# The stage between the two hops of a graph kernel: all node lots before the next product table, square sums on ScalarE, two table copies on VectorE, 64 early gathers instead of 40

## The chip, the cores and the metric

The kernel runs on one core of a Trainium2 chip. The metric is the device time of one execution in microseconds (us); lower is better. A core has TensorE (PE, with its weight loads as PEld), VectorE (DVE), ScalarE (ACT), GpSimd (POOL) and SyncE (SP), each with its own instruction queue, executed in order. They meet only through semaphores. DMAs are issued here by SP (block transfers) and POOL (indirect gathers).

## What is computed

A graph attention layer in two hops over 12500 nodes with 64 features and 212500 edges (the node's own edge among them), then a layer norm. The reference, cut to what matters:

```
def _hop(emb, head, tail, rel_e, W, N):
    a_input = jnp.concatenate([emb[head], emb[tail]], axis=-1)
    e = jnp.sum(a_input @ W * rel_e, axis=-1)
    e = jax.nn.leaky_relu(e, NEG_SLOPE)
    seg_max = jax.ops.segment_max(e, head, num_segments=N)
    ex = jnp.exp(e - seg_max[head])
    denom = jax.ops.segment_sum(ex, head, num_segments=N)
    alpha = ex / denom[head]
    agg = jax.ops.segment_sum(emb[tail] * alpha[:, None], head, num_segments=N)
    return agg + emb

for _ in range(2):
    emb = _hop(emb, head, tail, rel_e, W, N)
    norm = jnp.maximum(jnp.linalg.norm(emb, axis=-1, keepdims=True), 1e-12)
    emb = emb / norm
    res = 0.5 * res + emb
out = _layernorm(x + res, axis=-1)
```

## The kernel before

**Sorting.** A first part (up to line 628) sorts the edges by head and builds the first product table. The change doesn't touch it, but for the constant `EARLY`.

**A hop** is one block (lines 722 to 946). The edges lie in 55 groups of 32 chunks of 128. For each chunk POOL gathers the 128 tail rows from DRAM (`tab[hop]`) into `G` by one indirect DMA (L769). TensorE makes logits from the product table `PT`/`PTlo` (L784 to L787), VectorE reduces them against the gathered rows (L898); one group later the softmax weights come (ScalarE L849 to L862: the exponent, then each chunk's rows scaled into `wr`, which counts `sc_ok`), TensorE sums a chunk (L833), and VectorE folds it into `acc` (L939), 65 rows by 12672 columns. `G` holds two groups: from group 2 on, POOL waits before each eight gathers for `sc_ok` of the group two before (L766). The first `EARLY[hop]` gathers of groups 0 and 1 are issued ahead of the block by `gather_early` (L118), and the loop leaves them out (L761).

**Between the hops** stands a second block (lines 991 to 1219, `final` false). The 99 node blocks are 14 lots (NS) of 7 blocks (NG). It has two kinds of work:

- A lot: `rows` on TensorE transposes 7 blocks of `acc` into `psR` (waits for `nrow`, two buffers); `gather` on VectorE (L1156 to L1161) divides by the softmax sum and adds the node's old rows; `square` on ScalarE (L1079) squares them, `sum_up` on VectorE (L1166, L1167) sums the squares, `root` on ScalarE (L1083) and `unit` on VectorE (L1171, L1172) normalise the lot and count `e_new`. SP then writes the lot to `tab[1]` (L1002). When all 14 are written (`tabw`), POOL issues its early gathers of hop 1.
- The next product table, per lot: `turn` (TensorE, 7 transposes, L1041) and `turned_out` (ScalarE copy, L1109); `product` (L1051) and `high` (copy to bf16, L1113); `first_off` (L1057) subtracts the bf16 part, then `middle` copies twice (L1119 into `midn`, L1120 the upper half of `PT`); `second_off` (L1063) subtracts `midn`, and `low` copies the rest into `PTlo` (L1124), which counts `p_new`. `product` of lot g waits for `p_new` of lot g-2, as `psQ` has two buffers.

`table_work` writes the order out by hand for TensorE and ScalarE alike: turn 0, then for each t product t, turn t+1, second t-1, first t. It deals this list out among the lots (none for the first three, then one or two entries a lot); what is left follows the last lot. VectorE has none of the table. After the lots it zeroes `acc` for hop 1 (L1214), and mixes `res` (L1218), which SP writes back (L1011). The block ends when every engine is done, then hop 1's block starts. The last stage (after hop 1, `final` true) has lots too, with the squares summed on ScalarE by `square_sums` (L1090, seven instructions that also write their sum), and no table.

Of the kernel before, what the change touches and what calls it, by code (L numbers as in the profile page):

```python
# [6 lines left out]
def gnn_kernel(nc, x, src, dst, etype, rel, W, out):  # L7
# [41 lines left out]
    with ctx:  # L49
# [53 lines left out]
        EARLY = [24, 40]  # L103
# [18 lines left out]
        with ExitStack() as s0:  # L122
# [517 lines left out]
        n_tr, nrow, nsq, nsum, nroot, rooted, e_new, T_new, eT_new, m_new, m2_new, m3_new, hi_new, mid_new, p_new, tabw, n_out, y_out = (sem(n) for n in (  # L640
            "n_tr", "nrow", "nsq", "nsum", "nroot", "rooted", "e_new", "T_new", "eT_new", "m_new", "m2_new", "m3_new", "hi_new", "mid_new", "p_new", "tabw", "n_out", "y_out"))
# [23 lines left out]
        for hop in range(HOPS):  # L665
# [4 lines left out]
            with ExitStack() as s2:  # L670
# [166 lines left out]
                def _(act):  # L837
                    nc.scalar.copy(psI[:, 0:L], iota[:, :]).then_inc(cst, 1)
                    if not hop:
                        nc.scalar.copy(acc[:, :], zcol[0:V, 0:1].to_broadcast([V, WIDE])).then_inc(acc0, 1)  # L840
# [25 lines left out]
                def _(dve):  # L866
# [7 lines left out]
                    def step(g, p, k, logits, sums):  # L874
# [7 lines left out]
                        for u in range(CG):  # L882
# [40 lines left out]
                            for v in ((2 * (u - 14), 2 * (u - 14) + 1) if 14 <= u < 30 else ()):  # L923
                                if v == 0 and not hop and not reached(g, 2):
                                    dve.wait_ge(acc0, 1)
# [23 lines left out]
            with ExitStack() as s3:  # L949
# [23 lines left out]
                def table_work():  # L973
                    order = [("turn", 0)]
                    for t in range(NS + 1):
                        if t < NS:
                            order.append(("product", t))
                        if t + 1 < NS:
                            order.append(("turn", t + 1))
                        if t:  # L980
                            order.append(("second", t - 1))
                        if t < NS:
                            order.append(("first", t))
                    at = 0
                    for g in range(NS):
                        n = 0 if g < 3 else (1 if g % 3 == 0 else 2)
                        yield g, order[at:at + n]
                        at += n
                    yield NS, order[at:]
# [35 lines left out]
                def _(pe):  # L1025
# [18 lines left out]
                    def product(g):  # L1044
                        pe.wait_ge(eT_new, g + 1)
                        if g >= 2:
                            pe.wait_ge(p_new, g - 1)
                        flat = eTn[:, g % 2, :, :].rearrange("d k l -> d (k l)")
# [16 lines left out]
                    if final:  # L1065
                        for g in range(NS):
                            rows(g)
                    else:
                        for g, work in table_work():
                            if g < NS:  # L1070
                                rows(g)
                            for kind, t in work:
# [170 lines left out]
```

## Time and profile before

| | us |
|---|---|
| median of 3 runs | 5495.37 |
| the 3 runs | 5495.88, 5487.6, 5495.37 |
| span of the profiled execution | 5497.0 |

| engine | busy us | share of the span | instructions |
|---|---|---|---|
| PE | 3011.6 | 55% | 23513 |
| PEld | 2363.7 | 43% | 23525 |
| DVE | 4065.0 | 74% | 14407 |
| ACT | 1348.8 | 25% | 4964 |
| POOL | 3357.5 | 61% | 3535 |

The profiled execution is a single one; its span is 1.6 us above the median of the runs. Times are us from the span's start. A line number is that of the kernel before. A row of a timeline gives start, duration, engine, line, operation, what it writes and reads, how many are merged, and in brackets the idle time before it with what ended it. The shares of busy time are means over parts of the kernel with different limits; the stage that is changed is 126 of 5497 us long.

### The profile page before, as it was taken

To read this page: it belongs to the slowest core of one execution; us is meant where nothing else is said; L and a number is where in the kernel's file an instruction comes from. 1 tells how busy PE (TensorE), PEld (TensorE's weight loads), DVE (VectorE), ACT (ScalarE), POOL (GpSimd) and SP (SyncE) were. 2 spreads that over 40 slices of the span, in tenths; PEclk is the share of its full clock that TensorE was granted. 3 is DMA by queue.
4 is the path that set the end of the run, shared out by engine and by line. 5 is a ranking of instruction groups with operands and counts; after the bars stand their busy time and mean duration, and the time that the engine had idled before them with its cause. 6 is when DMAs were issued, how large, how long until landed. Compare 5 with 4: busy or idle time off the path is not lost. (4 is left out here: it accounts for less than half of the span.)

```text
span 5497.0 us, 102617 instructions
## 1 busy us (share of the span) xinstructions
PE 3011.6 (55%) x23513; PEld 2363.7 (43%) x23525; DVE 4065.0 (74%) x14407; ACT 1348.8 (25%) x4964; POOL 3357.5 (61%) x3535
## 2 busy tenths in 40 slices
PE   4331114565666666666665676665665666566562
PEld 1221013454544444455554445444444544444451
DVE  9999996677676777777676657767777676777777
ACT  3442222221212122121212432121211212121125
POOL 0000007777777777777777267777777777777770
PEclk9655556777777777777777667777776777777675
DMA  3000003222222222222222522222222222222223
GB/s 66 0 0 0 0 4 89 55 55 53 52 55 55 55 55 51 55 54 55 55 55 51 99 62 55 55 55 55 55 55 54 52 55 55 55 54 55 53 49 71
DMA packets 260902, 276.45 MB, mean 50 GB/s; under 512 B 166869, under 2 KB 175285, under 8 KB 260526
## 3 DMA queue, kind: packets, MB, share of 16 engines
q0 software_dynamic: 112640, 115.57, 10.8%
q1 hardware_dynamic: 147886, 157.55, 9.8%
q14 instruction: 346, 2.83, 0.2%
q8 instruction: 30, 0.49, 0.0%
HBM read 256.78 MB, written 16.09 MB: 50 GB/s over the span
## 5 line engine op out<-in xcount | busy, mean ns | idle before, releaser
L769 POOL DMA_INDIRECT G<-rows,ixs x3456 | 3281.7, 950 | 1072.1 <-issue 1023.2
L939 DVE SCALAR_TENSOR_TENSOR acc<-acc,aS,psY 65x128 f32 x3520 | 1206.4, 343 | 817.1 <-PE psY L833 557.9
L784 PE MATMUL psX<-PT,oht 128*128 x3532 | 946.6, 268 | 1182.8 <-DVE logit L898 1042.1
L833 PE MATMUL psY<-G,wr 128*65 128x128 f32 x7040 | 1287.4, 314 | 182.5 <-DVE acc L939 163.3
L898 DVE CUSTOM_DVE_ANT_0 junk<-psX,G 128x192 f32<-128x192 f32 x3520 | 1157.3, 346 | 221.9 <-DMA G<-rows,ixs 178.7
L784 PEld LDWEIGHTS psX<-PT,oht 128*128 128x128 bf16 x3532 | 410.4, 116 | 1476.5 <-issue 1462.3
L833 PEld LDWEIGHTS psY<-G,wr 128*65 128x65 f32 x7040 | 896.5, 163 | 272.9 <-issue 237.1
L787 PE MATMUL psX<-v2lo,oht 128*128 128x128 bf16 x3532 | 958.4, 271 | 0.0
L786 PE MATMUL psX<-v,oht 128*128 128x128 bf16 x3532 | 956.5, 271 | 0.0
L785 PE MATMUL psX<-PTlo,oht 128*128 x3532 | 934.7, 265 | 0.1
L862 ACT ACTIVATE wr<-G,wS 128x64 f32<-128x64 f32 x3520 | 862.9, 334 | 0.0
L849 ACT ACTIVATE arow<-dec 1x32 f32<-1x32 f32 x110 | 25.1, 228 | 2890.7 <-DVE dec L918 2890.7
L118 POOL DMA_INDIRECT G<-rows,ixs x64 | 69.8, 1091 | 927.6 <-DVE ixs L513 811.0
L888 DVE TENSOR_TENSOR G<-psI,offs 128x1024 f32<-128x1024 f32 x440 | 534.2, 1214 | 2.5
L787 PEld LDWEIGHTS psX<-v2lo,oht 128*128 128x128 bf16 x3532 | 445.4, 126 | 0.0
L785 PEld LDWEIGHTS psX<-PTlo,oht 128*128 128x128 bf16 x3532 | 414.4, 117 | 39.7
L786 PEld LDWEIGHTS psX<-v,oht 128*128 128x128 bf16 x3532 | 423.1, 120 | 0.0
L871 DVE TENSOR_SCALAR oht<-tb,tcol 128x1024 bf16<-128x1024 bf16 x444 | 235.4, 531 | 55.8 <-DVE G L888 17.9
L898 DVE DVE_READ_ACCUMULATOR2_ANT logit<- 128x1 f32 x3520 | 273.2, 78 | 0.0
L335 PE MATMUL psK<-identb,keys 128*128 128x128 bf16 x322 | 43.6, 311 | 406.1 <-DVEq L454 406.0
L409 DVE COPY_PREDICATED pay<-swap,pay 128x896 f32<-128x896 uint16 (+4 forms) x217 | 224.9, 1038 | 5.6 <-issue 0.4
L416 DVE COPY_PREDICATED pay<-swap,held 128x896 f32<-128x896 uint16 (+4 forms) x217 | 227.7, 1051 | 0.0
(176 smaller groups left out, 2281.2 us busy)
## 6 DMA issues: line engine op xcount, KB each, us to landing
tb<-types_lin SPq DMA_DIRECT2D x222, 512.0 KB
G<-rows,ixs POOLq DMA_INDIRECT x3520, 2.4
G<-rows SPq DMA_DIRECT2D x28, 224.0 KB, 4.7
res<-rows SPq DMA_DIRECT2D x28, 224.0 KB, 4.8
mt<-marks_d SPq DMA_DIRECT2D x110, 48.1 KB
rows<-G SPq DMA_DIRECT2D x2, 1568.0 KB, 12.4
rows<-G SPq DMA_DIRECT2D x14, 224.0 KB, 3.6
rows<-res SPq DMA_DIRECT2D x14, 224.0 KB, 4.3
```

Source lines behind the costliest of these rows:

```text
L416: last = nc.vector.copy_predicated(hi(pay), m, t)
L769: nc.gpsimd.indirect_dma_start(G[:, p, u, L:L + D], None, tab[hop], bass.IndirectOffsetOnAxis(ap=ixs[:, p, u:u + 1], axis=0)).then_inc(gat ...
L784: nc.tensor.matmul(x[:, 0:L], piece, PT[:, bass.ds(first, L)], start=True, stop=False)
L785: nc.tensor.matmul(x[:, 0:L], piece, PTlo[:, bass.ds(first, L)], start=False, stop=True)
L786: nc.tensor.matmul(x[:, L:2 * L], piece, v2[:, :], start=True, stop=False)
L787: nc.tensor.matmul(x[:, L:2 * L], piece, v2lo[:, :], start=False, stop=True).then_inc(x_ok, 1)
L833: nc.tensor.matmul(psY[:, v % 8, :], wr[:, v // 16, v % 16, :], G[:, pq, v, 0:L], start=True, stop=True).then_inc(y_ok, 1)
L862: nc.scalar.activation(wr[:, h, v % 16, 0:D], G[:, pq, v, L:L + D], ACT.Copy, scale=wS[:, pq, v:v + 1]).then_inc(sc_ok, 1)
L871: nc.vector.tensor_scalar(oht[:, piece, :, :].rearrange("t a e -> t (a e)"), tb[:, half, off:off + 8 * L], tcol[:, :], None, ALU.is_equal) ...
L888: link(nc.vector.tensor_tensor(G[:, p, u:u + 8, 0:L], psI[:, 0:L].unsqueeze(1).to_broadcast([L, 8, L]), offs[:, bass.ds(CG * g + u, 8)].un ...
L898: nc.vector.tensor_tensor_reduce(junk[:, u % 8, :], psX[:, u % 8, 0:L + D], G[:, p, u, :], 1.0, 0.0, ALU.mult, ALU.add, logit[:, p, u:u + ...
L939: nc.vector.scalar_tensor_tensor(spot, spot, aS[:, pq, v:v + 1], psY[:, v % 8, :], ALU.mult, ALU.add).then_inc(acc_ok, 1)
```

## The change

In the block between the hops: (a) TensorE and ScalarE run all 14 lots first, then the whole table list, instead of dealing the list out among the lots. (b) The squares of a lot are summed on ScalarE by `square_sums` (7 instructions), and VectorE's reduce L1166 goes; `sum_up` runs one lot and `unit` two lots behind `gather`. (c) Two of the five copies of a lot's table go from ScalarE to VectorE, after its mix: the upper half of `PT` (L1120) with a semaphore of its own, `top_new`, for which `product` also waits, and `PTlo` (L1124). (d) `acc` is zeroed for hop 1 by a ScalarE copy at the start of hop 1's block, as for hop 0, instead of the VectorE memset L1214. (e) All 64 gathers of groups 0 and 1 of hop 1 are early ones.

```diff
@@ -100,7 +100,7 @@
         ix_ok = sem("ix_ok")
         gath = [[sem(f"gath{p}{j}") for j in range(4)] for p in range(2)]
-        EARLY = [24, 40]
+        EARLY = [24, 2 * CG]
         spots = G[:, :, :, :].rearrange("l p u w -> l (p u) w")
@@ -637,8 +637,8 @@
         r_in = [sem(f"r_in{k}") for k in range(NB // 7)]
         mix_ok, mixw = sem("mix_ok"), sem("mixw")
         cen_ok, var_ok, eps_ok, dev_ok = (sem(n) for n in ("cen_ok", "var_ok", "eps_ok", "dev_ok"))
...
         hop_n = sem("hop_n")
         sp_turns = sem("sp_turns")
         pe_turns, dve_turns, pool_turns = sem("pe_turns"), sem("dve_turns"), sem("pool_turns")
@@ -836,8 +836,7 @@
                 @block.scalar
                 def _(act):
                     nc.scalar.copy(psI[:, 0:L], iota[:, :]).then_inc(cst, 1)
-                    if not hop:
-                        nc.scalar.copy(acc[:, :], zcol[0:V, 0:1].to_broadcast([V, WIDE])).then_inc(acc0, 1)
+                    nc.scalar.copy(acc[:, :], zcol[0:V, 0:1].to_broadcast([V, WIDE])).then_inc(acc0, 1)
                     def step(g, p, k, logits, sums):
                         if not sums:
@@ -921,8 +920,8 @@
                                 link(nc.vector.scalar_tensor_tensor(arg[:, :], mt[:, pq, L:2 * L], psL[0:CG, 192:193], mx[:, :], ALU.add, ALU.max))
                                 nc.vector.tensor_tensor(arg[:, :], lT[:, :], arg[:, :], ALU.subtract).then_inc(ar_ok, 1)
                             for v in ((2 * (u - 14), 2 * (u - 14) + 1) if 14 <= u < 30 else ()):
-                                if v == 0 and not hop and not reached(g, 2):
-                                    dve.wait_ge(acc0, 1)
+                                if v == 0 and not reached(g, 2):
+                                    dve.wait_ge(acc0, hop + 1)
                                 if v == 0:
                                     dve.wait_ge(ws_ok, G0 + q + 1)
                                     dve.wait_ge(fdl[pq], 16 * (hop * USES[pq] + kq + 1))
@@ -971,22 +970,16 @@
                 def table_work():
-                    order = [("turn", 0)]
+                    yield "turn", 0
                     for t in range(NS + 1):
                         if t < NS:
-                            order.append(("product", t))
+                            yield "product", t
                         if t + 1 < NS:
-                            order.append(("turn", t + 1))
+                            yield "turn", t + 1
                         if t:
-                            order.append(("second", t - 1))
+                            yield "second", t - 1
                         if t < NS:
-                            order.append(("first", t))
-                    at = 0
-                    for g in range(NS):
-                        n = 0 if g < 3 else (1 if g % 3 == 0 else 2)
-                        yield g, order[at:at + n]
-                        at += n
-                    yield NS, order[at:]
+                            yield "first", t
                 @block.sync
                 def _(sp):
@@ -1045,6 +1038,7 @@
                         pe.wait_ge(eT_new, g + 1)
                         if g >= 2:
                             pe.wait_ge(p_new, g - 1)
+                            pe.wait_ge(top_new, g - 1)
                         flat = eTn[:, g % 2, :, :].rearrange("d k l -> d (k l)")
                         both = wqp[:, :, :].rearrange("d a t -> d (a t)")
                         for w in halves:
@@ -1062,22 +1056,14 @@
                         for w in halves:
                             last = nc.tensor.matmul(psQ[0:T, g % 2, w], lessb[0:T, 0:T], midn[:, g % 2, w], start=False, stop=True, skip_group_check=True)
                         last.then_inc(m3_new, 1)
-                    if final:
-                        for g in range(NS):
-                            rows(g)
-                    else:
-                        for g, work in table_work():
-                            if g < NS:
-                                rows(g)
-                            for kind, t in work:
-                                {"turn": turn, "product": product, "first": first_off, "second": second_off}[kind](t)
+                    for g in range(NS):
+                        rows(g)
+                    if not final:
+                        for kind, t in table_work():
+                            {"turn": turn, "product": product, "first": first_off, "second": second_off}[kind](t)
                 @block.scalar
                 def _(act):
-                    def square(g):
-                        act.wait_ge(nsq, g + 1)
-                        nc.scalar.activation(tmp[:, g % 2, :, :], lot(g), ACT.Square).then_inc(nsum, 1)
-
                     def root(g):
                         act.wait_ge(nroot, hop * NS + g + 1)
                         nc.scalar.activation(st[:, 2, part(g)], st[:, 1, part(g)], ACT.Sqrt).then_inc(rooted, 1)
@@ -1087,7 +1073,7 @@
                         act.wait_ge(nsq, hop * NS + g + 1)
                         for k in range(NG):
                             b = g * NG + k
-                            last = nc.scalar.activation(tmp[:, 0, k, :], lot(g)[:, k, :], ACT.Square, accum_out=st[:, 3, b:b + 1])
+                            last = nc.scalar.activation(tmp[:, 0 if final else g % 2, k, :], lot(g)[:, k, :], ACT.Square, accum_out=st[:, 3, b:b + 1])
                         last.then_inc(nsum, 1)
                     def spread_sums(g):
@@ -1116,12 +1102,7 @@
                         act.wait_ge(m2_new, g + 1)
                         if g >= 2:
                             act.wait_ge(m3_new, g - 1)
-                        nc.scalar.copy(midn[:, g % 2, :], psQ[0:T, g % 2, 0:NG * L])
-                        nc.scalar.copy(PT[T:2 * T, cols(g)], psQ[T:2 * T, g % 2, 0:NG * L]).then_inc(mid_new, 1)
-
-                    def low(g):
-                        act.wait_ge(m3_new, g + 1)
-                        nc.scalar.copy(PTlo[0:T, cols(g)], psQ[0:T, g % 2, 0:NG * L]).then_inc(p_new, 1)
+                        nc.scalar.copy(midn[:, g % 2, :], psQ[0:T, g % 2, 0:NG * L]).then_inc(mid_new, 1)
                     if final:
                         for g in range(NS + 2):
@@ -1134,12 +1115,14 @@
                             if 0 <= g - 1 < NS:
                                 spread_sums(g - 1)
                     else:
-                        for g, work in table_work():
+                        for g in range(NS + 1):
                             if g < NS:
-                                square(g)
-                                root(g)
-                            for kind, t in work:
-                                {"turn": turned_out, "product": high, "first": middle, "second": low}[kind](t)
+                                square_sums(g)
+                            if g:
+                                root(g - 1)
+                        for kind, t in table_work():
+                            if kind != "second":
+                                {"turn": turned_out, "product": high, "first": middle}[kind](t)
                 @block.vector
                 def _(dve):
@@ -1162,8 +1145,6 @@
                     def sum_up(g):
                         dve.wait_ge(nsum, hop * NS + g + 1)
-                        if not final:
-                            link(nc.vector.tensor_reduce(st[:, 3, part(g)], tmp[:, g % 2, :, :], AX.X, ALU.add))
                         nc.vector.tensor_scalar(st[:, 1, part(g)], st[:, 3, part(g)], 1.0e-24, None, ALU.max).then_inc(nroot, 1)
                     def unit(g):
@@ -1203,19 +1184,23 @@
                             if 0 <= g - 2 < NS:
                                 normal(g - 2)
                     else:
-                        for g in range(NS + 1):
+                        for g in range(NS + 2):
                             if g < NS:
                                 gather(g)
-                            if g:
-                                unit(g - 1)
-                            if g < NS:
-                                sum_up(g)
-
-                        link(nc.vector.memset(acc[:, :], 0.0))
+                            if 0 <= g - 1 < NS:
+                                sum_up(g - 1)
+                            if g >= 2:
+                                unit(g - 2)
+
                         dve.wait_ge(e_new, NS)
                         for g in range(NS):
                             dve.wait_ge(r_in[g], 16)
                             nc.vector.scalar_tensor_tensor(res[:, part(g), :], res[:, part(g), :], 2.5, lot(g), ALU.mult, ALU.add).then_inc(mix_ok, 1)
+                        for g in range(NS):
+                            dve.wait_ge(m2_new, g + 1)
+                            nc.vector.tensor_copy(PT[T:2 * T, cols(g)], psQ[T:2 * T, g % 2, 0:NG * L]).then_inc(top_new, 1)
+                            dve.wait_ge(m3_new, g + 1)
+                            nc.vector.tensor_copy(PTlo[0:T, cols(g)], psQ[0:T, g % 2, 0:NG * L]).then_inc(p_new, 1)
                     hop_at["n"] = link.n
             hops.close()
```

## Rows read from the trace of the kernel before

**Rows 1.** Busy time of each engine by stretch: PE, PEld, DVE, ACT, POOL, PEclk, DMA share, GB/s.

```profile
3072.00:3198.00 126.00, 100.60 (x303) 45.87 (x308) 60.74 (x128) 73.50 (x100) 39.55 (x40) 0.53 0.59 113
3198.00:5419.00 2221.00, 1343.58 (x11169) 1086.81 (x11169) 1579.42 (x6410) 476.11 (x2100) 1632.28 (x1720) 0.72 0.23 56
```

**Rows 2.** Timeline of POOL, from the first early gather into hop 1's loop.

```profile
3134.18 0.94 POOL L118 DMA_INDIRECT G<-rows,ixs  x1 [97.76 <-DMA rows<-G]
...
3145.41 1.30 POOL L118 DMA_INDIRECT G<-rows,ixs  x1 [0.30 <-issue]
...
3198.51 0.94 POOL L769 DMA_INDIRECT G<-rows,ixs  x1 [12.90 <-POOLq L949]
...
3232.48 0.94 POOL L769 DMA_INDIRECT G<-rows,ixs  x1 [3.73 <-issue]
```

**Rows 3.** Timeline of ScalarE, hop 1's first instruction and first scalings.

```profile
3197.89 0.27 ACT L838 COPY psI<-iota 128x128 f32<-128x128 f32 x1 [0.28 <-PEq L949]
...
3229.70 3.92 ACT L862 ACTIVATE wr<-G,wS 128x64 f32<-128x64 f32 x16
```

**Rows 4.** Timeline of TensorE in the stage: a fast turn, one table cycle, the last product.

```profile
3096.86 0.93 PE L1041 MATMUL psEn<-ident,G 128*64 128x128 f32 x7
...
3140.19 3.32 PE L1051 MATMUL psQn<-eTn,wqp 64*128 64x512 f32 x4 [0.22 <-ACT PTlo L1124]
3143.44 1.70 PE L1041 MATMUL psEn<-ident,G 128*64 128x128 f32 x7
3145.07 0.95 PE L1063 MATMUL psQn<-midn,lessb 64*64 64x512 bf16 x2
...
3188.58 3.32 PE L1051 MATMUL psQn<-eTn,wqp 64*128 64x512 f32 x4 [0.22 <-ACT PTlo L1124]
```

**Rows 5.** Timeline of ScalarE's table copies in the stage, the last two of them at its end.

```profile
3146.06 0.90 ACT L1124 CAST PTlo<-psQn 64x896 bf16<-64x896 f32 x1
...
3194.77 0.90 ACT L1120 CAST PT<-psQn 64x896 bf16<-64x896 f32 x1
3196.71 0.90 ACT L1124 CAST PTlo<-psQn 64x896 bf16<-64x896 f32 x1 [1.04 <-PE psQn L1063]
```

**Rows 6.** Timeline of VectorE in the lots: one undisturbed lot, a stall, the last unit.

```profile
3080.34 0.16 DVE L1156 TENSOR_SCALAR st<-psR 128x7 f32<-128x7 f32 x1
...
3082.85 0.61 DVE L1166 TENSOR_REDUCE st<-tmp 128x7 f32<-128x448 f32 x1
...
3083.58 0.16 DVE L1156 TENSOR_SCALAR st<-psR 128x7 f32<-128x7 f32 x1
...
3093.77 0.17 DVE L1156 TENSOR_SCALAR st<-psR 128x7 f32<-128x7 f32 x1 [3.62 <-PE psR L1031]
...
3130.87 0.62 DVE L1172 TENSOR_TENSOR G<-G,st 128x448 f32<-128x448 f32 x1
```

**Rows 7.** Timeline of ScalarE in the last stage: first and last of seven square sums.

```profile
5428.02 0.26 ACT L1090 ACTIVATE tmp<-G 128x64 f32<-128x64 f32 x1 [1.07 <-DVE G L1161]
...
5429.61 0.19 ACT L1090 ACTIVATION_READ_ACCUMULATOR tmp<-G 128x1 f32 x1
```

**Rows 8.** Groups by line and shape: count | busy us, mean ns | idle us before.

```profile
L888 DVE TENSOR_TENSOR G<-psI,offs 128x1024 f32<-128x1024 f32 x440 | 534.2, 1214 | 2.5
...
L840 ACT COPY acc<-zcol 65x12672 f32<-65x12672 f32 x1 | 10.7, 10747 | 0.0
...
L1218 DVE SCALAR_TENSOR_TENSOR res<-res,G 128x448 f32<-128x448 f32 x14 | 7.6, 616 | 0.0
```

**Rows 9.** Timeline of SP in the stage: the issues of loads and table writes, merged.

```profile
3085.02 15.74 SPq L998 DMA_DIRECT2D res<-rows  x14
3100.80 31.08 SPq L1002 DMA_DIRECT2D rows<-G  x14
```

**Rows 10.** Two stretches of 5 us in the stage; PEclk is the third number from the end.

```profile
3095.00:3100.00 5.00, 3.79 (x27) 2.22 (x25) 4.35 (x11) 3.40 (x6) 0.00 (x0) 1.00 1.34 219
3185.00:3190.00 5.00, 4.45 (x12) 2.10 (x14) 0.00 (x0) 4.24 (x5) 0.61 (x1) 0.50 0.06 13
```

More of the change, by code:

```diff
@@ L639, in gnn_kernel @@
         cen_ok, var_ok, eps_ok, dev_ok = (sem(n) for n in ("cen_ok", "var_ok", "eps_ok", "dev_ok"))
-        n_tr, nrow, nsq, nsum, nroot, rooted, e_new, T_new, eT_new, m_new, m2_new, m3_new, hi_new, mid_new, p_new, tabw, n_out, y_out = (sem(n) for n in (
-            "n_tr", "nrow", "nsq", "nsum", "nroot", "rooted", "e_new", "T_new", "eT_new", "m_new", "m2_new", "m3_new", "hi_new", "mid_new", "p_new", "tabw", "n_out", "y_out"))
+        n_tr, nrow, nsq, nsum, nroot, rooted, e_new, top_new, T_new, eT_new, m_new, m2_new, m3_new, hi_new, mid_new, p_new, tabw, n_out, y_out = (sem(n) for n in (
+            "n_tr", "nrow", "nsq", "nsum", "nroot", "rooted", "e_new", "top_new", "T_new", "eT_new", "m_new", "m2_new", "m3_new", "hi_new", "mid_new", "p_new", "tabw", "n_out", "y_out"))
         hop_n = sem("hop_n")
```

## Prediction

> **What bounds the kernel now.** I read the stretches first, then each engine's timeline inside the short one. The table of stretches [rows 1] shows a stage of 126 us between the two hops and the 2221 us of the second hop behind it. In the hop POOL is busy 1632 us with 1720 gathers. One gather takes 0.94 us, and the next starts 0.30 us after its end, so each costs 1.25 us. That pace runs unbroken from the restart at 3232.48 to the last gather of the hop; 1696 gathers lie there, and nothing else in the hop is as full. The gathers bound the hop.
>
> What can the change move, then? Only the moment at which that unbroken run starts. POOL's own rows [rows 2] show three steps before it: 40 early gathers from 3134.18 on; 12.90 us idle (from 3185.6) until the stage ends; 24 gathers of groups 0 and 1 from 3198.51, and then 3.73 us idle to 3232.48. The gather of group 2 waits for `sc_ok` (L766), that is for eight scaled chunks of group 0. ScalarE's rows [rows 3] show the loop's first instruction at 3197.89 and the scaling at 3229.70. Eight of 16 scalings (3.92 us) end at 3231.7, 0.8 us before POOL restarts. So POOL restarts 34.6 us after the loop's start S = 3197.89, and it would with no gather left over: the consumers set it. The whole case is the new S.
>
> S is set by the table chain. In TensorE's timeline [rows 4] a lot is `product` 3.25 us (3140.19 to 3143.44), `turn` 1.63, `second_off`, `first_off`, and comes again after 6.91 us ((3188.58 - 3140.19) / 7), with 0.22 us idle before `product`. The link that closes the cycle is ScalarE's `low` (L1124) [rows 5]: it starts 0.99 us after `second_off` (3145.07 to 3146.06 in the same pattern), takes 0.90, and the product starts 0.14 later: 3.25 + 1.63 + 0.99 + 0.90 + 0.14 = 6.91. ScalarE's five copies take 4.5 us of the 6.91, so ScalarE as a whole isn't the bound; TensorE and this one copy are.
>
> **The lots.** Before, a lot costs VectorE 3.24 us when nothing stalls (3080.34 to 3083.58) [rows 6], and the last `unit` ends at 3131.5, because `rows` stands behind table work in TensorE's queue (the wait of 3.62 us for psR at 3093.77; 14 x 3.24 would be 45 us, it took 58). The change takes away the reduce at L1166, 0.65 us with its handover, and all table work from between. ScalarE gets seven square sums for one Square: from 5428.02 to 5429.80 in the final stage [rows 7], 1.78 us, plus 0.21 for the root: 2.0 us, less than VectorE's new 3.24 - 0.65 = 2.59, so they hide beside it. The new order (sum_up of g-1, unit of g-2) gives each root a whole lot to arrive in. Gather 3 starts about 3 x 0.65 us before 3083.58, at 3081.6; gather 13 ten lots on, at 3107.5, and ends at 3109.3. Its square sums end at 3111.1, its root at 3111.5, the last `unit` at 3112.9. That is 18.6 us earlier than now. The added waits are met: `rows(g)` waits for `nrow(g-2)` as before, with one 1.0 us job per 2.59.
>
> **The table, now all behind the lots.** ScalarE is free at 3111.5. Copy out 0.90 and handover: product 0 at 3112.6. Product 1 follows 5.95 us later (3.25 + 1.63, then the copy 0.90 and its handovers), at 3118.5. From there on the closing link is the `low` copy, now on VectorE. No row shows VectorE copying 896 f32 columns out of PSUM. Bounds: 0.90 us, what ScalarE needs [rows 5], and 1.21 us, VectorE's L888 with 1024 columns and PSUM (psI) among its sources [rows 8]. L888 is one column per 1.04 ns (1.07 us) and 0.15 more; 896 columns make 0.93 + 0.15 = 1.08, which I take, being the same engine and source. The cycle is then 6.91 + 0.18 = 7.09 us (6.91 to 7.22). (The Trainium skill, VectorE: DVE Perf Modes, section on the TRN2 errata, charges a copy from PSUM 120 cycles and one per column on VectorE against 172 on ScalarE's faster clock: 1.06 us against 0.89. The trace has 0.90 for the second. By it the cycle would be 7.07. That is a rule against moving these copies.) The other copy, `top`, is off the chain: VectorE has 7.09 us for two copies. The mix (L1218, 7.6 us [rows 8]) stands before them in its queue: from 3112.9 to 3120.6, and the first `low` is wanted at 3124.4. The first `top`, 1.08 us from 3120.6, is done before that too, so product 2's added wait for `top_new` costs nothing.
>
> Product 2 is at 3118.5 + 7.09 = 3125.6, product 13 at 3125.6 + 11 x 7.09 = 3203.6. Before, product 13 was at 3188.58 and S 9.31 us behind it. Of this 0.90 goes (L1120 leaves ScalarE's queue between `middle` and `second_off`) and 0.18 comes: 8.6. New S = 3212.2, **14.3 us later** than 3197.89.
>
> Why later, with shorter lots? Counted back from product 13, the kernel before starts product 5 at 3133.3; the changed kernel starts product 3 at 3132.7. The overlap given up is two lots less 0.6, 13.2 us; the slower `low` adds 10 x 0.18 = 1.8; the shorter tail gives 0.7 back: 14.3. The lots' 18.6 us don't reach S.
>
> **The gathers.** `rows<-G` writes: SP issues the first at 3100.80 behind the `res` loads, whose 14 took 15.74 us, 1.12 each [rows 9]. At 1.0 to 1.12 us each the 14 writes are issued by 3115 to 3116.5, after the last lot. The first gather now starts 2.7 us after the last issue (3131.5 to 3134.18); I take 3119.5, bounds 3118 to 3121. 64 x 1.25 = 80 us: POOL ends at 3199.5, 12.7 us before the new S, so hidden. In the loop 24 gathers of 1.25 us go, but they end in the 3.73 us idle wait before the `sc_ok` gate: worth 0. The restart stays S + 34.6. If the table were quicker, the 80 us would be the floor: S not before 3199.8, 1.9 us later than now.
>
> **acc.** VectorE loses a memset of 10.6 us that nothing on the path waits for. ScalarE gets a copy at the start of hop 1, as at the start of hop 0: 10.75 us [rows 8]. It ends by S + 11.3, and ScalarE's scalings, behind which the first sum into acc stands, are at S + 31.8 [rows 3]. Worth 0; if that slack of 20 us were gone it would cost its 10.75. SP's `rows<-res` writes move from 3145 to about 3117, beside the gathers, as they are now.
>
> **Sum.** 0 (acc) + 0 (24 gathers) + 14.3 = 14.3 us on a profiled span of 5497.0, that is 5511; this execution stands 1.6 us above the median of 5495.37. Forecast 5495.4 + 14 = **5509 us**, 0.25% slower. Its own range: start of the table 2 us either way, cycle 6.91 to 7.22 over 11 lots (-2, +1.5): 5505 to 5514.
>
> **Rivals.**
> (1) TensorE's clock rises in the table. The rows [rows 10] show the granted clock at 1.00 (2.4 GHz) from 3095 to 3100, after TensorE had run products, turns and rows almost without a gap, and 0.50 (1.2 GHz) elsewhere in the stage, even at 3185 to 3190 with TensorE busy 4.45 of 5 us. The changed kernel has 90 us of dense work. If the clock rises there, turn and product take about half (turn 0.93 at 3096.86 [rows 4]), and the cycle is set by product 1.7, turn 0.8, `second_off` 0.5, `low` 1.2: about 4.1 us, 3 us less a lot. Four such lots bring S down to POOL's floor of 3199.8: +1.9 us, 5497. Against: it did not happen in eight cycles of the same order before; for: the cycle's length and gaps change, and the lowest of the three runs, 5487.6, is 8 us under the others, as such a rise would make it. (The Trainium skill, TensorE: Matmul & The Clock Gate, Part 1, says that "the default state is throttled, and activity releases the throttle"; by that the dense table should run at 2.4 GHz. The trace bears it out for 5 us and denies it for 60.) Chance 0.30, not slower.
> (2) The gathers alone count. If POOL could run on from the loop's start, the 24 gathers fewer would save 30 us against 14.3 lost: S + 34.6 becomes a gate that opens earlier, 5479, faster. It decides where `sc_ok` comes before S + 18. Against it: the 3.73 us idle at 3232.48 and the eight scalings that end just before. For it: only the count. Chance 0.10.
> (3) ScalarE binds the lots: if its 2.0 us and the handovers to VectorE don't overlap, a lot costs 1.8 + 1.8 + 0.8 = 4.4 us instead of 2.59; from the third lot on that is 11 x 1.8 = 20 us more, S at 3232, 5529. Against it: in the order of the code each sum has a lot of slack. A smaller stall of this kind gives 5515. Chance 0.07, slower.
> (4) VectorE's copies slow POOL. Gathers beside L1218 took 1.30 instead of 0.94 us (3145.41 [rows 2]). Were it so for 28 copies of 1.08 us, 24 gathers would lose 0.36 each, 9 us: floor at 3208.5. With the table at 1.2 GHz it is hidden; with a risen clock it gives 5506. L1218 reads only SBUF, the copies read PSUM, so the likeness is weak. Chance 0.05.
>
> **How the numbers follow.** Forecast 0.48; rivals 0.30, 0.10, 0.07, 0.05. A measurement of this kernel tells about 0.2%, 11 us, from no change: the line is 5506.4, near the forecast, so 0.08 of its 0.48 fall within. Slower: 0.40 + 0.07 + 0.03 (a late rise of the clock) = 0.50. Same: 0.08 + 0.27 + 0.05 = 0.40. Faster: 0.10. The range for 8 in 10 has to take in rival 1: 5493 to 5514.
>
> **What would show it.** In the changed trace: lots on VectorE every 2.6 us, last `unit` near 3113; product 0 near 3112.6 and then every 7.1 us with the clock at 0.50; `tensor_copy` from PSUM at 1.08; POOL's 64 gathers from 3119.5 to 3199.5 and one idle stretch up to about 34.6 us after the loop's start. Wrong if the loop starts before 3208, if POOL restarts less than 34 us behind it, or if the rest of hop 1 is not as long as before.

## The result

| | us |
|---|---|
| before, median of 14 runs | 5490.1 (5485.54 to 5496.07) |
| changed, median of 14 runs | 5502.66 (5499.65 to 5504.63) |
| ratio, changed to before | 1.0017, 95% interval 1.0010 to 1.0024 |
| span of the profiled execution, before and changed | 5497.0, 5500.4 |

The change makes the kernel slower by 9 us (the ratio) to 13 us (the medians); the time lies in the range, 6 us under the forecast. The runs before fall into two groups, 5485 to 5490 and 5494 to 5496; the forecast was set against a median of three, two of them of the upper group. So part of its closeness is chance: it expected 14 us more than 5495.4, and the kernel takes 13 more than 5490.1.

Line numbers of the changed kernel differ after L838: `root` is L1069, `square_sums` L1076, `rows` L1024, `turn` L1034, `product` L1045, `high` L1099, `turned_out` L1095, `middle` L1105, mix L1198, the copies on VectorE L1201 (`top`) and L1203 (`low`), the scalings L861.

The stretches of the changed kernel, as in [rows 1]:

```profile
3070.60:3203.90 133.30, 76.42 (x304) 38.28 (x308) 71.32 (x141) 65.10 (x254) 62.60 (x64) 0.67 0.59 113
3203.90:5422.50 2218.60, 1339.66 (x11169) 1088.07 (x11169) 1582.31 (x6409) 486.52 (x2100) 1606.57 (x1696) 0.74 0.21 56
```

The stage was 125.8 us long (3072.1 to 3197.9) and is 133.3. The stage is counted from SP's first issue in it to ScalarE's first instruction of hop 1. The account of the span: the stage starts 1.5 us earlier, is 7.5 longer, POOL's restart stands 34.3 us behind the loop's start instead of 34.6, and the rest takes 2262.2 instead of 2264.5 (5500.4 - 3238.2 against 5497.0 - 3232.5). -1.5 + 7.5 - 0.3 - 2.3 = 3.4, the difference of the two spans. That last term is of the size by which the rest varies: from the restart to the last gather, the profiles of this study have 2122 to 2130 us.

What ended the stage? TensorE's timeline of the changed kernel, against [rows 4]:

```profile
3110.81 3.35 PE L1045 MATMUL psQn<-eTn,wqp 64*128 64x512 f32 x4 [6.42 <-ACT eTn L1095]
...
3123.87 3.32 PE L1045 MATMUL psQn<-eTn,wqp 64*128 64x512 f32 x4 [0.36 <-issue]
...
3130.93 3.32 PE L1045 MATMUL psQn<-eTn,wqp 64*128 64x512 f32 x4 [0.36 <-issue]
...
3137.99 1.74 PE L1045 MATMUL psQn<-eTn,wqp 64*128 64x512 f32 x4 [0.36 <-issue]
...
3142.33 1.74 PE L1045 MATMUL psQn<-eTn,wqp 64*128 64x512 f32 x4 [0.74 <-ACT eTn L1095]
...
3177.05 1.74 PE L1045 MATMUL psQn<-eTn,wqp 64*128 64x512 f32 x4 [0.74 <-ACT eTn L1095]
```

Products 0, 2 and 3 take 3.3 us, and products 2, 3 and 4 start 7.06 us apart, as worked out. Product 4 takes 1.74: the clock has risen. From there a lot costs 4.34 us. Two stretches of 5 us show the granted clock (third number from the end), to be read beside [rows 10]:

```profile
3125.00:3130.00 5.00, 5.00 (x14) 1.90 (x13) 0.26 (x1) 1.80 (x2) 3.77 (x4) 0.50 1.06 234
3145.00:3150.00 5.00, 4.26 (x19) 1.74 (x18) 2.35 (x3) 3.34 (x5) 3.78 (x5) 1.00 0.13 26
```

It is 0.50 (1.2 GHz) in the first although TensorE is busy all 5 us, and 1.00 (2.4 GHz) in the second. The rise comes at 3137.7. Before it TensorE was busy 7.9 of 20 us in the lots (3080 to 3100), idle from 3104.4 to 3110.8, and busy 25.6 of 26.9 us in the table, all at 0.50. The last copy of the table, on VectorE, ends at 3183.0, 15 us sooner than in the kernel before:

```profile
3181.93 1.08 DVE L1203 CAST PTlo<-psQn 64x896 bf16<-64x896 f32 x1 [0.40 <-PE psQn L1057]
```

Then 21 us pass in which VectorE, ScalarE and TensorE do nothing. POOL and ScalarE:

```profile
3116.56 3.17 POOL L118 DMA_INDIRECT G<-rows,ixs  x1 [81.89 <-DMA rows<-G]
3120.03 0.94 POOL L118 DMA_INDIRECT G<-rows,ixs  x1 [0.30 <-issue]
...
3197.42 0.94 POOL L118 DMA_INDIRECT G<-rows,ixs  x1 [0.30 <-issue]
3238.18 0.94 POOL L769 DMA_INDIRECT G<-rows,ixs  x1 [39.82 <-ACT wr L861]
```

```profile
3180.38 0.90 ACT L1105 CAST midn<-psQn 64x896 bf16<-64x896 f32 x1 [0.65 <-PE psQn L1051]
3203.90 0.27 ACT L838 COPY psI<-iota 128x128 f32<-128x128 f32 x1 [22.62 <-PEq L948]
3204.10 10.75 ACT L839 COPY acc<-zcol 65x12672 f32<-65x12672 f32 x1
```

POOL's 64 gathers end at 3198.4, and the loop starts only 5.5 us behind them. Rival 1 of the prediction came true, but its floor of 3199.8 came out as 3203.9: the gathers end 1.1 us sooner than worked out, and 5.5 us follow them where it had 0.3. As in [rows 2] POOL's restart waits for the scalings, now by name, and its 24 gathers fewer in the loop bring nothing: 39.8 us idle instead of 12.9, 30 us of gathers and 3.7 idle.

### The profile page after: what moved, and what is told of

Read it like the earlier page. It is cut to its first block and busy times, and to the rows that moved or that the text cites. A ratio compares the mean times of both kernels' runs of the same rounds, so it can differ in the third digit from the quotient of the medians.

```text
span 5500.4 us, 102787 instructions
## 1 busy us (share of the span) xinstructions
PE 2994.5 (54%) x23514; PEld 2374.3 (43%) x23525; DVE 4081.7 (74%) x14420; ACT 1350.7 (25%) x5119; POOL 3353.6 (61%) x3535
## 5 line engine op out<-in xcount | busy, mean ns | idle before, releaser
L833 PE MATMUL psY<-G,wr 128*65 128x128 f32 x7040 | 1322.2, 321 | 165.4 <-DVE acc L938 137.7
L833 PEld LDWEIGHTS psY<-G,wr 128*65 128x65 f32 x7040 | 922.6, 167 | 260.0 <-issue 215.9
L861 ACT ACTIVATE wr<-G,wS 128x64 f32<-128x64 f32 x3520 | 862.9, 334 | 0.0
```

Source lines behind the costliest of these rows:

```text
L833: nc.tensor.matmul(psY[:, v % 8, :], wr[:, v // 16, v % 16, :], G[:, pq, v, 0:L], start=True, stop=True).then_inc(y_ok, 1)
L861: nc.scalar.activation(wr[:, h, v % 16, 0:D], G[:, pq, v, L:L + D], ACT.Copy, scale=wS[:, pq, v:v + 1]).then_inc(sc_ok, 1)
```

## Experiments

Two theories: **F**, POOL's early gathers and what follows the last of them end the stage; **C**, TensorE's clock decides how long the table takes, and whether it rises is open at each execution. Ratios are against runs of the kernel before on the same chip, 27 to 29 of them beside runs 1 to 4 and 9 to 11, 17 beside 5 to 8. Those of 5 to 8 were made on a chip where the kernel before took 5506.5, 10 to 16 us more, so ratios are compared there. "Kernel 5" is the kernel of experiment 5.

**1. 40 early gathers in the changed kernel.**

```diff
-        EARLY = [24, 2 * CG]
+        EARLY = [24, 40]
```

> The changed kernel with 40 early gathers instead of 64, all else kept. In the changed kernel the table ends at 3183, the last early gather at 3198.4, and hop 1's block starts at 3203.9. Theory F (POOL's 64 gathers and 5.3 us behind the last of them end the stage): 24 gathers of 1.25 us move into the loop, where they end before the gate of the first reused buffers, so the loop starts at the table's end near 3183.5 and POOL resumes its unbroken run 20 us sooner: 5482, 20 us less than the changed kernel, where TensorE's clock rises in the table; 5509 in an execution where it does not. Rival (the count of early gathers costs and gives nothing, as the prediction's sum had it): no change against the changed kernel, 5503.

Measured: 5486.84 (5474.8 to 5510.04 in 12 runs), ratio 0.9993 (0.9979 to 1.0006). The profiled execution: the clock rises at product 5, the block of hop 1 starts at 3185.8, POOL restarts at 3220.16 (34.4 behind), span 5482.7. The stage is 116.2 us long instead of 133.3. Both theories: without the floor of 64 gathers the time follows the table, and it spreads by 35 us. Two runs stand at 5509.4 and 5510.0. They have no profile, but a table at 1.2 GHz to its end fits them: from product 2 at 3122.87, 11 lots of 7.06 and 8.6 us more (product 13 to the loop in experiment 3) would start the loop at 3209.1, 23.4 us behind this profile's, and 5484.4 + 23.4 is 5508. With 64 gathers the quick end of this spread is cut off by the floor.

**2. 64 early gathers in the kernel before** (`EARLY = [24, 2 * CG]`).

> The kernel before with 64 early gathers instead of 40, all else kept: part (e) alone. Theory F: POOL starts at 3134.2, 64 gathers take 82 us with the slow ones, 5.5 us follow: the loop starts at 3221 instead of 3197.9, whatever the table does, about 24 us slower than the slower half of the before runs: 5518, and with little spread between executions. Rival (the gathers alone count, rival 2 of the prediction): 24 gathers fewer in the loop, the loop 30 us shorter, 5490 to 5465. Rival (e is worth 0): 5490.

Measured: 5520.07 (5518.64 to 5534.55 in 5 runs), ratio 1.0047 (1.0034 to 1.0060): 24 us slower by the medians, 26 by the ratio, as F has it; the two rivals fall. The profiled execution is the slowest of the five (5534.55), and its stage starts 7 us later than in the first profile. The last early gather and the loop's start in its profile, POOL first, then ScalarE:

```profile
3222.48 0.95 POOL L118 DMA_INDIRECT G<-rows,ixs  x1 [0.30 <-issue]
3263.01 0.94 POOL L769 DMA_INDIRECT G<-rows,ixs  x1 [39.58 <-ACT wr L862]
```

```profile
3190.54 0.90 ACT L1124 CAST PTlo<-psQn 64x896 bf16<-64x896 f32 x1 [1.04 <-PE psQn L1063]
3228.96 0.27 ACT L838 COPY psI<-iota 128x128 f32<-128x128 f32 x1 [37.52 <-PEq L949]
```

The table has been done for 37 us when the loop starts, 5.5 us behind the gather's end. Part (e) is what costs. This trace also shows what the prediction didn't find in the kernel before: in its own order the clock can rise inside the table, here at product 8 (TensorE):

```profile
3154.86 3.32 PE L1051 MATMUL psQn<-eTn,wqp 64*128 64x512 f32 x4 [0.22 <-ACT PTlo L1124]
...
3161.78 1.74 PE L1051 MATMUL psQn<-eTn,wqp 64*128 64x512 f32 x4 [0.22 <-ACT PTlo L1124]
```

That such a rise makes the lower group of the runs before fits this, but no profile of that group was taken.

**3. and 4. A burst of 16 matmuls ahead of the table,** with 40 and with 64 early gathers.

```diff
                     if not final:
+                        for _ in range(16):
+                            nc.tensor.matmul(psQ[:, 1, 0:4 * L], lessb[:, :], PT[:, 0:4 * L], start=True, stop=True)
                         for kind, t in table_work():
```

> The changed kernel with 40 early gathers and with 16 added matmuls (128x512, bf16, into the second psQ buffer, which product 1 overwrites) on TensorE between its last rows and turn 0, where it idles 6.4 us. They compute nothing that is used. Theory C (TensorE's clock decides the table's length, 7.06 us a lot at 1.2 GHz and 4.34 at 2.4): the clock is at 2.4 GHz from the first product on instead of from product 4 on, the table ends 4 x 2.7 = 11 us sooner, at 3172 to 3176, where POOL's 40 gathers end too (3174): 5473, and a narrow spread. Rival (the clock is not moved by such a burst, or not kept by the table): as the changed kernel with 40 early gathers, about 5482, or up to 5509 if the added matmuls shift the phase so that it never rises.

> The changed kernel with the same 16 added matmuls and all 64 early gathers. Theory F: POOL still ends at 3198.4 and the stage at 3203.9, so nothing is gained: 5503. Rival (the table's end sets the start of the loop): 11 us less than the changed kernel, 5492.

Measured: 5496.65 (5476.11 to 5507.88 in 12 runs), ratio 0.9997 (0.9986 to 1.0008); and 5504.57 (5501.3 to 5509.89 in 10), ratio 1.0018 (1.0009 to 1.0027). The second agrees with F in its ratio, but its profile has the table ending last (the loop at 3208.3, the last gather's end at 3199.2), so it decides little. The first missed: no gain, no narrow spread. Its TensorE says why:

```profile
3109.87 1.77 PE L1045 MATMUL psQn<-eTn,wqp 64*128 64x512 f32 x4 [1.52 <-ACT eTn L1097]
...
3113.51 1.77 PE L1045 MATMUL psQn<-eTn,wqp 64*128 64x512 f32 x4 [0.32 <-ACT eTn L1097]
...
3120.30 3.32 PE L1045 MATMUL psQn<-eTn,wqp 64*128 64x512 f32 x4 [3.16 <-DVE PTlo L1205]
```

The burst did raise the clock: products 0 and 1 took 1.77. Product 2 then waited 3.16 us for the `low` copy, which stood behind the 7.6 us mix in VectorE's queue; after that it is at 3.32 and stays there for 12 lots (loop start 3206.6). At 1.2 GHz that wait did not exist, as the prediction says: a quicker table makes it one.

**5. The clock kept up.** 40 early gathers, the mixes dealt behind the first seven lots' `low` copies, TensorE dense from the table's start.

```diff
+                        def fill(n):
+                            for _ in range(n):
+                                nc.tensor.matmul(psR[:, 0, 0:4 * L], lessb[:, :], offs[:, 0:4 * L], start=True, stop=True)
                         for kind, t in table_work():
...
+                            if kind == "turn" and t == 0:
+                                pe.wait_ge(nrow, (hop + 1) * NS)
+                                fill(14)
+                            if kind == "first":
+                                fill(1)
...
                             nc.vector.tensor_copy(PTlo[0:T, cols(g)], psQ[0:T, g % 2, 0:NG * L]).then_inc(p_new, 1)
+                            for m in ((2 * g, 2 * g + 1) if g < NS // 2 else ()):
+                                dve.wait_ge(r_in[m], 16)
+                                nc.vector.scalar_tensor_tensor(res[:, part(m), :], res[:, part(m), :], 2.5, lot(m), ALU.mult, ALU.add).then_inc(mix_ok, 1)
```

> The changed kernel with 40 early gathers, the 14 mixes dealt two by two behind the first seven lots' low copies instead of ahead of all copies, and TensorE kept dense: 14 added matmuls (128x512, bf16, into psR, which nobody reads any more) behind turn 0 and one behind every first_off. They compute nothing that is used. In the run with the burst of 16 the clock rose before product 0 and fell again while product 2 waited 3.16 us for the low copy that stood behind the mix. Theory C (the clock falls where TensorE waits in the table's first lots, and stays where the table is dense): the clock is at 2.4 GHz from product 0 to the end, 4.34 us a lot, the table ends at about 3173, POOL's 40 gathers and their tail at 3174: 5471, and the runs lie within 5 us. Rival (dense or not, it is chance): runs spread from 5471 to 5510 as with 40 early gathers alone.

Measured: 5485.12 (5482.54 to 5486.48 in 5 runs), ratio 0.9962 (0.9949 to 0.9976): 21 us faster than the kernel before on its chip, all runs within 4 us. The number 5471 missed, most likely because of the chip; what it says against the kernel before (about 20 us) holds. The clock is up from the table's start to its end:

```profile
3118.62 1.77 PE L1045 MATMUL psQn<-eTn,wqp 64*128 64x512 f32 x4
...
3126.62 1.74 PE L1045 MATMUL psQn<-eTn,wqp 64*128 64x512 f32 x4 [0.52 <-issue]
...
3170.01 1.74 PE L1045 MATMUL psQn<-eTn,wqp 64*128 64x512 f32 x4 [0.52 <-issue]
```

```profile
3170.00:3175.00 5.00, 4.46 (x18) 2.12 (x19) 2.84 (x3) 2.90 (x4) 3.78 (x5) 1.00 0.15 26
```

The stage starts at 3075.8 here and is 104.8 us long, 21 less than before. The table ends it: its last copy ends at 3180.31 and the loop starts 0.30 behind it. POOL's last early gather ended at 3175.72.

```profile
3179.23 1.08 DVE L1209 CAST PTlo<-psQn 64x896 bf16<-64x896 f32 x1 [0.40 <-PE psQn L1057]
3180.61 0.27 ACT L838 COPY psI<-iota 128x128 f32<-128x128 f32 x1 [2.03 <-PEq L948]
```

**6. The two copies back on ScalarE** (part (c) alone undone in kernel 5).

```diff
                         nc.scalar.copy(midn[:, g % 2, :], psQ[0:T, g % 2, 0:NG * L])
+                        nc.scalar.copy(PT[T:2 * T, cols(g)], psQ[T:2 * T, g % 2, 0:NG * L]).then_inc(mid_new, 1)
+
+                    def low(g):
+                        act.wait_ge(m3_new, g + 1)
+                        nc.scalar.copy(PTlo[0:T, cols(g)], psQ[0:T, g % 2, 0:NG * L]).then_inc(p_new, 1)
```

> The same kernel with the two table copies back on ScalarE: part (c) alone undone. At 2.4 GHz ScalarE's five copies of 0.90 us and their handovers make 4.6 to 4.9 us a lot, more than the 4.34 with two of them on VectorE. Theory C: the chain is ScalarE's then, 13 lots by 0.3 to 0.5 us more, S 4 to 7 us later than in the kernel with both: 5476. Rival (the prediction's rule: VectorE's copy is 0.18 us slower and lies on the path, so ScalarE's is better): 2 us faster than that kernel, 5469.

Measured: 5483.71 (5480.78 to 5485.94 in 5 runs), ratio 0.9960 (0.9946 to 0.9973). The stage is 108.0 us, 3.2 longer; a lot costs 4.51 instead of 4.34 (3158.30 to 3162.81):

```profile
3158.30 1.74 PE L1044 MATMUL psQn<-eTn,wqp 64*128 64x512 f32 x4 [0.69 <-ACT PTlo L1118]
...
3162.81 1.74 PE L1044 MATMUL psQn<-eTn,wqp 64*128 64x512 f32 x4 [0.69 <-ACT PTlo L1118]
```

The direction inside the stage is theory C's, its size half. The whole time doesn't show it: this kernel is 1.4 us quicker by the medians, and the five runs of each kernel spread over 4 to 5 us. So what part (c) is worth in the end stays open.

**7. The reduce back on VectorE** (part (b) alone undone in kernel 5: one Square of the lot on ScalarE, `tensor_reduce` in `sum_up`).

> The same dense kernel with one Square a lot on ScalarE and the reduce back on VectorE: part (b) alone undone. Theory: with nothing dealt into the lots their length sets the table's start: 0.65 us by 14 lots = 9 us later, 5480. Rival (the lots are off the path, as in the kernel before): 5471.

Measured: 5489.86 (5487.6 to 5491.22 in 7 runs), ratio 0.9974 (0.9963 to 0.9986), 4.7 us over kernel 5; the stage is 110.8 us, 6.0 longer. With the lots first their length counts, at two thirds of the 9 us expected.

**8. 52 early gathers in the changed kernel** (`EARLY = [24, 52]`).

> The changed kernel with 52 early gathers, no added matmuls. Theory F (the stage ends with POOL: first early gather at 3116.6, 1.25 us each, 5.3 us behind the last): S at 3189, 15 us before the changed kernel's, no execution under 5486, and those at 5509 where the clock never rises. Rival (nothing follows the last gather, the 5.3 us belong to something else that stays): S at 3203.9 as in the changed kernel, 5502.

Measured: 5499.66 (5498.11 to 5515.79 in 10 runs), ratio 0.9994 (0.9985 to 1.0003). Four runs stand within 0.3 us of each other at 5498.1 to 5498.4 and none below: a floor. Two stand at 5511.6 and 5515.8. In the profiled execution the clock rose at product 7 only (3165.4), and the table ended last, at 3197.7, so this profile doesn't show POOL's end. F has its floor and its cut-off in the times. That the floor moved by the 15 us expected is shown only roughly: it stands 8 us below the kernel before, the changed kernel 9 to 13 above it, on other chips.

**9. The kernel before, its order kept, with its clock kept up** (14 added matmuls behind the last rows, one behind each later `first_off`).

```diff
                         for g, work in table_work():
                             if g < NS:
                                 rows(g)
+                            if g == NS - 1:
+                                pe.wait_ge(nrow, hop * NS + NS - 1)
+                                fill(14)
                             for kind, t in work:
                                 {"turn": turn, "product": product, "first": first_off, "second": second_off}[kind](t)
+                                if g == NS and kind == "first":
+                                    fill(1)
```

> The kernel before, its dealt-out order and its 40 early gathers kept, with added matmuls on TensorE that compute nothing used: 14 (128x512, bf16, into a psR buffer already read) behind the rows of the last lot and one behind each later first_off. Theory C with F: the clock rises near 3128, the nine lots of the table left then cost 4.5 us instead of 6.9 less the 5 us of added matmuls, so the table ends near 3182; POOL's 40 gathers (from 3134.2) and their tail end at 3190 and set S: 8 us earlier than 3197.9, 0.998 of before where before is at its usual, and a spread of some 3 us. The all-lots-first order is then worth the rest, about 0.002. Rival (the order alone made the gain of the dense kernel): no faster than before.

Measured: 5487.6 (5485.79 to 5491.71 in 11 runs), ratio 0.9988 (0.9979 to 0.9998), span 5484.1. The last table copy starts at 3172.15, the last early gather at 3181.23, hop 1's block at 3185.76: POOL ends the stage, 3.6 us behind its gather, and it is 117.9 us long, 7.9 less than before. So with the clock up the dealt-out order is bound by when POOL may start: its first early gather is 62.9 us behind the stage's start, in kernel 5 46.2. There the table ends last (experiment 5).

```profile
3181.23 0.94 POOL L118 DMA_INDIRECT G<-rows,ixs  x1 [0.30 <-issue]
```

```profile
3172.15 0.90 ACT L1133 CAST PTlo<-psQn 64x896 bf16<-64x896 f32 x1 [1.04 <-PE psQn L1063]
3185.76 0.27 ACT L838 COPY psI<-iota 128x128 f32<-128x128 f32 x1 [12.71 <-PEq L949]
```

**10. Kernel 5 without its added matmuls.**

> The dense kernel without its added matmuls: lots first, 40 early gathers, mixes dealt behind the low copies. Theory C (the added matmuls are what makes the clock rise at the table's start): executions spread over 30 us again, as with 40 early gathers alone, some near the dense kernel's time, some 30 us over it. Rival (the mix that stood ahead of the copies was what let the clock fall): narrow, and as fast as the dense kernel.

Measured: 5490.98 (5475.73 to 5509.73 in 11 runs), ratio 1.0004 (0.9992 to 1.0016). The spread of 34 us is back: the added matmuls fix the clock, the mix doesn't. Its profiled execution is one where the clock rose at product 1 by itself; the stage is 105.5 us and the span 5474.0, the shortest of all. So in its quickest executions this kernel needs no added matmuls; what they bring is that every run is one of these. In the medians this is worth 0.4%: the ratio is 1.0004 here and 0.9962 in experiment 5, on different chips.

**11. The changed kernel again** beside 9 and 10.

> The changed kernel itself, beside the others on one chip. Theory F: narrow, at POOL's end, except where the clock never rises (7 us more); 20 us over the dense kernel with 40 early gathers.

Measured: 5505.83 (5502.13 to 5508.81 in 10 runs), ratio 1.0023 (1.0014 to 1.0033), the profiled execution with the loop at 3203.9 although the clock rose 14 us later (3151.7) than in the first profile: the same floor. Narrow, as F has it. By ratios it stands 33 us above kernel 5 (1.0023 - 0.9962, of 5495), where 20 were expected; the two were run on different chips.

## Why the number held and the likeliest case didn't, step by step

| step | worked out | measured in the changed kernel |
|---|---|---|
| a lot on VectorE | 2.59 us | 2.59 (3080.05 to 3082.64) |
| last `unit` ends (stage start 1.5 earlier) | 3112.9 | 3111.3 |
| product 0 | 3112.6 | 3110.8 |
| VectorE's copy from PSUM | 1.08 | 1.08 to 1.10 |
| table cycle at 1.2 GHz | 7.09 | 7.06 |
| first early gather | 3119.5 | 3116.6, but it took 3.17 |
| 64 gathers end | 3199.5 | 3198.4 |
| restart behind the loop's start | 34.6 | 34.3 |
| cycle at 2.4 GHz | 4.1 | 4.34 |
| loop's start, forecast and rival 1 | 3212.2, 3199.8 | 3203.9 |

The lots and the copies, of which the lines of VectorE show one lot and the groups by shape the copies:

```profile
3080.05 0.16 DVE L1139 TENSOR_SCALAR st<-psR 128x7 f32<-128x7 f32 x1
...
3082.64 0.16 DVE L1139 TENSOR_SCALAR st<-psR 128x7 f32<-128x7 f32 x1
...
3110.66 0.63 DVE L1153 TENSOR_TENSOR G<-G,st 128x448 f32<-128x448 f32 x1
```

```profile
L1201 DVE CAST PT<-psQn 64x896 bf16<-64x896 f32 x14 | 15.3, 1095 | 0.4
L1203 DVE CAST PTlo<-psQn 64x896 bf16<-64x896 f32 x14 | 15.2, 1083 | 33.2 <-PE psQn L1057 33.2
```

**The sum.** The sign is right, and the number within 7 us, but by another way than the forecast's: in both profiles of the changed kernel the clock rises, and POOL, not the table, ends the stage. The forecast named its own sign of this, "Wrong if the loop starts before 3208"; it starts at 3203.9. That the number came so close is luck in good part: the table ended 29 us before the forecast's 3212, POOL's 64 gathers and their tail gave 21 of them back, and the base was the upper group of the runs before. The forecast's case, the table at 1.2 GHz to its end, seems to exist and to be priced right: it fits the 5509.4 and 5510.0 of experiment 1 against 5509, in 2 of 12 runs there. Mostly the clock rises at some lot. (The range of this case adds up to 5513 at its upper end; 5514 was written.)

**The missed term.** Rival 1 set its floor at the last gather's end; 5.5 us lie between that and the loop's start. The kernel before hides such a tail: its 40 gathers end at 3185.6, 12 us before its loop. The "12.90 us idle" there was read as free; the first 3.6 of it at least are not, by experiment 9. With the term (5.5 where 0.3 was) rival 1 is 5502.5 instead of 5497. The measured median of 5502.66 agrees, but from a base 5 us higher than the 14 runs have.

**Step (e), "worth 0".** Right in the forecast's own case, where the table ends at 3212. In the executions as they are it accounts for the loss: experiment 1 has the changed kernel level with the one before at 40 gathers (ratio 0.9979 to 1.0006), and experiment 2 finds a loss of the same kind, 26 us, without parts (a) to (d).

**Steps (a), (b), (c).** That the overlap given up costs two lots holds at 1.2 GHz by the rows: from product 2 at 3123.87, 11 lots of 7.06 would put product 13 at 3201.5, 14.5 us later in its stage than in the kernel before. At 2.4 GHz a lot of the table is 4.34 us, and all lots first is ahead (experiments 5 and 9: stages of 104.8 and 117.9 us, both with 40 gathers). These two kernels differ in parts (a) to (d) and in the mix; taking (b) or (c) back in kernel 5 costs 6.0 and 3.2 us of stage, so not all of the 13 is the order's. Part (b)'s square sums hide beside VectorE as worked out, and part (d)'s copy of 10.75 us delays nothing.

**Rivals 2 to 4.** Rival 2 fell in experiment 2. The lots keep VectorE's pace of 2.59 us, so ScalarE doesn't bind them (3). For 4, the gathers beside VectorE's copies from PSUM take 0.94 us; beside the mix, the first takes 3.17.

**The clock.** The prediction gave its rise 0.30 with eight cycles of the kernel before as evidence against. (The Trainium skill, TensorE: Matmul & The Clock Gate, Part 1: "the default state is throttled, and activity releases the throttle". The runs bear it out for the added matmuls: with them the granted clock rose to 1.00 at 3117.7, 3117.4 and 3125.1 in experiments 5 to 7 and at 3123.0 in experiment 9, before or at the next product. They don't for the table alone: the changed kernel kept TensorE busy for 25.6 of 26.9 us before its clock rose, the kernel before stayed at 0.50 from 3105 to the end of its table.) Which executions of the table release it, and at which product, is not explained. It was 4 and 6 in the two profiles of the changed kernel, 5 and 7 with 40 and 52 early gathers, 1 in experiment 10, 8 in experiment 2, and none in the kernel before.

## What to carry to other kernels

An engine's queue that runs ahead of a barrier sets the barrier: before work is pulled in front of it, compare its end, tail included, with the end of what was last, at the quickest that the rest can be. Where two engines' stages end within a few us of each other, a gain on one is only seen when the other is shortened too. Where a kernel's times spread in groups, look for the stage whose clock differs before reading a median of three.

## What the runs showed of the hardware

- Between the end of POOL's last indirect DMA and the start of the next block lie 5.54 us in the changed kernel (3198.36 to 3203.90) and 5.53 us with 64 gathers in the kernel before (3223.43 to 3228.96); 3.59 us in experiment 9, with 40 gathers. In the changed kernel the last gather's bytes have moved by about 3199.6, so some 4.3 of the 5.5 us are no transfer. What fills them, and whether the count of gathers sets their length, is not shown.
- One gather beside a VectorE operation with both inputs and its output in SBUF, 448 f32 columns each (the mix), takes 3.17 us, and 3.04 to 4.04 in the other profiles whose first early gather falls beside the mix; five took 1.30 in the kernel before. With the mixes dealt later, the first one takes 0.95 (3121.95, experiment 5), but 14 later ones take 1.19 to 1.27 instead of 0.94.
- The same table of 14 lots takes 7.06 us a lot at 1.2 GHz and 4.34 at 2.4 (`product` and `turn` fall from 3.32 and 1.70 us to 1.74 and 0.96). At 2.4 GHz each `product` waits 0.74 us for ScalarE's copy `eTn`.
- TensorE busy 5.00 of 5 us (3125 to 3130) was still granted 0.50; the rise came 8 us later, at 3137.7. A wait of 3.16 us was followed by the fall in experiment 3.
